# First weights ahead of x on one DMA queue, value weights on another, six dummy matmuls in place of seven

### What is the reference?

```python
# layer 0: x is (128, n) per image, n = 1024
phi, theta, g = w_phi @ x + b_phi, (w_theta @ x + b_theta).T, (w_g @ x + b_g).T
attn = softmax(theta @ phi, axis=-1)
x1 = (w_mask @ (attn @ g).T + b_mask) + x
# layer 1: q and k are two small convolutions with relu between them
q, k = w1b @ relu(w1a @ x1 + b1a) + b1b, w2b @ relu(w2a @ x1 + b2a) + b2b
out = x1 + x1 @ softmax(q.T @ k, axis=-1).T
```

### Which lines change?

The transfer of `w_first` moves from ACT's queue to SP's, ahead of the four quarters of x. The transfer of `w_value` moves from SP's queue, where it stood behind the first quarter of x, to ACT's. The number of dummy matmuls goes from seven to six.

```diff
-WARM_UP = 7
+WARM_UP = 6
...
         @block.sync
         def _(sp):
+            sp.dma_start(w_first[:, :], first_weights).then_inc(first_loaded, 16)
             for n in range(QUARTERS):
                 sp.dma_start(x_sb[:, quart(n)], x[:, quart(n)]).then_inc(x_loaded[n], 16)
-                if n == 0:
-                    sp.wait_ge(value_zeroed, 1)
-                    sp.dma_start(w_value[:VALUE_ROWS, :], value_weights).then_inc(value_loaded, 16)
...
-            act.dma_start(w_first[:, :], first_weights).then_inc(first_loaded, 16)
+            act.wait_ge(value_zeroed, 1)
+            act.dma_start(w_value[:VALUE_ROWS, :], value_weights).then_inc(value_loaded, 16)
             run(probs[0, 0][:, 0, 0:1], zeros[:, 0:1], ACT.Exp)
```

### Where does the old version spend its time?

The page is one execution under the profiler, slowest core; times in us unless marked ns, Lnnn a source line. Parts: engine busy times, 40 slices in busy tenths (PEclk is TensorE's granted clock), DMA queues, the critical chain, the costliest instruction groups (busy, mean ns, idle before and its releaser), DMA issues.

```text
span 67.9 us, 1290 instructions; the slowest of 8 cores (67.5 to 67.9 us)
## 1 busy us (share of the span) xinstructions
PE 64.4 (95%) x476; PEld 60.2 (89%) x476; DVE 42.9 (63%) x103; ACT 39.0 (57%) x85; POOL 8.0 (12%) x18
## 2 busy tenths in 40 slices
PE   5999999999999999999999999999999999999940
PEld 5979798899999999999998999899888999999930
DVE  1007699998996409980399548911997869957050
ACT  3508768285263486557785769678737656636300
POOL 6804254940000000000000000000000000000000
PEclk9999999999999999999999999999999999999997
DMA  0862480000000000000000000000000000022202
GB/s 0 157 152 80 104 321 0 0 0 0 10 0 0 0 0 0 0 0 10 5 5 0 0 0 0 0 10 0 0 0 0 0 0 0 0 81 83 77 0 77
DMA packets 1812, 1.99 MB, mean 29 GB/s; under 512 B 205, under 2 KB 1678, under 8 KB 1806
## 3 DMA queue, kind: packets, MB, share of 16 engines
q1 hardware_dynamic: 1662, 1.84, 9.3%
q10 hardware_dynamic: 144, 0.07, 0.5%
HBM read 1.38 MB, written 0.52 MB: 28 GB/s over the span
## 4 chain that ended last, share of the span: by engine, by line
PE 90%; DVE 6%; issue 0%
PE acc L458 39%; PE nat L394 10%; PE st L434 6%; PE st L430 6%; PE st L432 5%; PE nat L499 5%; PE acc L334 3%; PE post L405 3%; PE post L478 3%; PE nat L405 2%; DVE first_max L656 2%; PE post L458 2%; PE post L469 2%; PE post L350 1%; DVE phi_one L631 1%; DVE res L727 1%
## 5 line engine op out<-in xcount | busy, mean ns | idle before, releaser
L554 ACT ACTIVATE probs<-st 128x512 f32<-128x512 f32 x32 | 19.1, 597 | 12.9 <-PE st L432 8.0
L656 DVE TENSOR_REDUCE part_max<-nat 128x1 f32<-128x512 f32 x28 | 18.4, 686 | 2.3 <-PE nat L394 1.8
L458 PE MATMUL acc<-g_val,probs 128*128 128x129 f32 x128 | 17.1, 276 | 0.0
L458 PEld LDWEIGHTS acc<-g_val,probs 128*128 128x128 f32 x128 | 16.1, 191 | 0.6
L458 PE MATMUL acc<-v_val,probs 128*128 128x129 f32 x112 | 15.2, 275 | 0.0
L458 PEld LDWEIGHTS acc<-v_val,probs 128*128 128x128 f32 x112 | 13.9, 191 | 0.2
L430 PE MATMUL st<-theta,phi 128*128 128x256 f32 x32 | 9.1, 305 | 0.0
L432 PE MATMUL st<-theta_max,phi_one 65*128 65x256 f32 x30 | 7.9, 284 | 0.0
L434 PE MATMUL st<-q,k 128*128 128x256 f32 x32 | 7.1, 304 | 0.0
L394 PE MATMUL nat<-k,q 128*128 128x512 f32 x16 | 6.4, 445 | 0.0
L430 PEld LDWEIGHTS st<-theta,phi 128*128 128x128 f32 x32 | 6.1, 190 | 0.1
(11 more groups left out here) (91 smaller groups left out, 86.9 us busy)
## 6 DMA issues: line engine op xcount, KB each, us to landing
x_sb<-x_dram SPq DMA_DIRECT2D x4, 128.0 KB, 3.9
xt<-x_turned_dram SPq DMA_DIRECT2D x1, 512.0 KB, 3.7
out_dram<-res SPq DMA_DIRECT2D x3, 128.0 KB, 1.8
w_late<-late_dram SPq DMA_DIRECT2D x1, 192.0 KB, 3.8
out_dram<-res SPq DMA_DIRECT2D x2, 64.0 KB, 1.7
w_first<-w_dram ACTq DMA_DIRECT2D x1, 68.0 KB, 3.2
w_value<-value_dram SPq DMA_DIRECT2D x1, 65.0 KB
```

What stands on the lines that cost most here:

```text
L458: last = mm(sums_of(n, c), probs[t, u][:, i, chunk(c)], value[:, 2 * u + i, :], start=clears, stop=u == units[-1] and i == 1, skip_group_c ...
L554: run(probs[t, u][:, :, :], st[n % 2][:, :].rearrange("p (m n) -> p m n", m=2), ACT.Exp).then_inc(probs_ready, 1)
L656: vec.reduce_max(to, nat[NAT_RING["nat", n]][:, :], AX.X, negate=negate).then_inc(part_max_ready, 1)
```

### How fast was the old version?

| what | value |
|---|---|
| median of 3 runs | 71.36 us (71.53, 70.02, 71.36) |
| profiled execution's own time | 69.7 us |
| its span, slowest core | 67.9 us (cores 67.5 to 67.9) |
| granted TensorE clock, cores | 0.995 to 1.000 |
| PE busy | 64.4 us (95%) |
| PEld busy | 60.2 us (89%) |
| DVE busy | 42.9 us (63%) |
| ACT busy | 39.0 us (57%) |
| DMA, bytes moved | 1.99 MB |

### What was predicted before the run?

TensorE's chain was taken as the bound. The dummy's removal counted nothing and x's later landing 0.1 us, a sum of +0.1 us (error 0.3 us either way); the forecast was 71.3 us, range 69.8 to 71.9 us.

### Faster or slower?

The edit cost 4.6% of the run time.

The changed kernel is slower: 73.14 us in the median of 4 runs (72.88 to 73.71), against 70.69 us for the kernel before in 4 runs beside them. The ratio is 1.046, with a 95% interval of 1.036 to 1.057. It leaves out two of those runs of before, 71.36 and 71.53 us; against the mean of all four it is 3.5% more. In 6 of the 22 further runs of before that the experiments brought, one core of eight had a span over 1 us longer than the other seven. The profiled execution took 72.88 us, with a span of 71.1 us on its slowest core (67.9 us before).

What follows compares the result with a forecast made beforehand.

Steps and rivals of the forecast that it cites:

- the bound is TensorE's chain, and a shift at its start moves the end by as much: Whole kernel: TensorE holds 90% of the last chain; moving the first projection moves the end equally if later stages keep order.
- taking a dummy away alone gains nothing: Before the first projection: one dummy is 0.48 us; removing it only widens TensorE's idle time from 0.22 to about 0.7 us.
- x would land at 4.1 us: First quarter of x, issued behind the first weights at 1.12 us, expected to land at 4.1 us, 0.1 us later.
- the value weights on ACT's queue cost nothing: Value weights still follow the memset clearing their tile; no earlier wait was put down to them, so no cost was counted.
- The clock as the way to the slower side: TensorE's start: lower clock stays about ten more weight loads, 0.14 us each, 1.4 us in all, giving 72.8 us; chance 0.06.
- The spread of before: Whole-kernel times of before: three between 70.02 and 71.53 us, more apart than the change should move them.

### Why was the prediction wrong?

I predicted 71.3 us and no change that stands out, in a range of 69.8 to 71.9 us. The changed kernel took 73.14 us, 4.6% more than the kernel before (interval 3.6 to 5.7%).

The main cause is that TensorE starts its real work late, and with its clock still at the lower level, on some cores of almost every run, and the slowest of eight cores sets the time. In the profiled executions the slowest core's first projection began at 5.71 us in place of 4.03 us (1.68 us), and from there to the first exponential it took 6.50 us in place of 4.90 us (1.60 us); the span grew by 3.2 us. Both parts of the change do this: with the sixth dummy as the last and the queues untouched, the kernel took 2.3% more (interval 2.0 to 2.6%); with both transfers moved and the seventh dummy put back, 3.0% more (2.6 to 3.4%; 3.6% in the mean of its four runs). Core spans of 69.0 us or more, of 32 each, were 9, 14, and with both parts 28; before they were 6 of 176.

- **That the bound is TensorE's chain, and a shift at its start moves the end by as much.** Right. 1.68 and 1.60 us at the start are 3.28 us, and the span grew by 3.2 us.
- **That taking a dummy away alone gains nothing.** Right in sign, but what follows is the first step that failed: I priced the wider idle time, 0.22 to about 0.7 us, at nothing in the sum. It cost 2.3%, about 1.6 us. With only this dummy taken away, 9 of 32 core spans were 69.1 to 69.8 us, against 6 of 176 at 69.0 us or more with seven dummies and 0 of 80 with eight. On one such core the clock stayed at the lower level until past 8.4 us (two weight loads in 0.55 us), on a core with the same start it was up at 6.2 us (0.31 us), and the spans differed by 1.7 us. Another of the nine had its data late as well. Why one core misses the early rise and another with the same start does not stays open.
- **That x would land at 4.1 us.** This is the second step that failed, on five of eight cores, by over a microsecond. I took the time to landing of before, 3.1 us, and moved only the issue. With the weights ahead of it on its queue and the value weights on the other, the first quarter of x took 4.1 to 4.4 us on five of eight cores and landed at 5.3 to 5.6 us. With only the weights moved ahead it was 3.8 us on three of eight; in four profiled executions with x at the head of its queue it was 3.8 us at most, on one core of 32, and 3.5 us or less on the others. The earlier weights (2.7 us) were worth nothing, since the projection needs both.
- **That the value weights on ACT's queue cost nothing.** Right for the changed kernel, as far as its one trace goes: no core's weight loads wait for them. Elsewhere they can cost: with x and the first weights left as before and only the value weights moved, behind the first weights on ACT's queue, one core of eight waited 2.05 us for them.
- **The clock as the way to the slower side.** The mechanism was the right one, and its price, 1.4 us, near the 1.6 us found on the slowest core. That its time, 72.8 us, lies near the measured 73.14 us is partly luck: it left the late data out, and took as its base 71.36 us, a time of before that is itself 1.5 us above its usual one. What was wrong is the chance of 0.06. I thought of one core, on which it may happen or not; the metric is the worst of eight. If one core has a long span in 9 of 32 cases, as with six dummies alone, at least one of eight has it in 1 - (23/32)^8 = 93% of runs (an estimate that takes cores as independent), and it came in all four runs.
- **The spread of before.** I read three times between 70.02 and 71.53 us as noise that would hide the change. They were most likely the same effect: in 22 more runs of before, the 6 that took 71.22 to 71.75 us had one core each at 69.0 us or more, the other 16 took 69.65 to 70.15 us, and with an eighth dummy all 10 runs were between 69.75 and 70.23 us. For the 71.53 and 71.36 us runs themselves no core spans are known. The spread was a sign that the start stood at an edge.

The clock's part is shown from the other side too. With both transfers moved and eleven dummies in place of six, TensorE was busy until x had landed on seven of eight cores; the start was late on every core (5.28 to 5.62 us), but all 32 spans were at 68.3 to 69.7 us, and the loss fell from 4.6% to 2.0%. So about half of it, or a little more, was the clock and the rest the late start. The two don't add up: in one execution a core with x late alone was 1.1 us over an undisturbed one, a core with the clock late alone 2.2 us, and a core with both 2.4 us.

The low clock has a second form, which the changed kernel's core 0 shows. Its weight loads (start, us, engine, work):

```profile
2.83 0.55 PEld L497 LDWEIGHTS nat<-const-float32-0.0 128*128 128x128 f32 x2
5.64 0.30 PEld L332 LDWEIGHTS acc<-x_sb,w_first 128*128 128x128 f32 x2 [2.26 <-issue]
...
8.88 0.55 PEld L332 LDWEIGHTS acc<-x_sb,w_first 128*128 128x128 f32 x2
```

and its granted clock (columns: window, busy time of PE, PEld, DVE, ACT and POOL, granted clock, DMA share, GB/s):

```profile
4.50:7.50 3.00, 1.60 (x9) 1.42 (x10) 0.96 (x2) 1.04 (x3) 0.45 (x2) 1.00 0.32 111
7.70:11.00 3.30, 3.30 (x13) 2.71 (x12) 1.78 (x4) 1.43 (x4) 0.92 (x3) 0.50 0.63 209
11.20:12.00 0.80, 0.80 (x9) 0.76 (x8) 0.48 (x1) 0.62 (x2) 0.43 (x1) 1.00 0.00 0
```

The last two loads of the dummies took 0.55 us together, the lower level; the pair behind the wait for x took 0.30 us, the upper level (2.4 GHz). So by these loads the clock rose while TensorE stood idle or just before it did. From 7.7 to 11.0 us, with TensorE busy all the time, the granted clock is 0.50, which is the level of 1.2 GHz; from 11.2 us on it is back. The fall comes behind the idle time, while work is running. A mean clock of 0.976 marks such cores: 7 of 32 with the changed kernel, 4 of 32 with its seventh dummy put back, and none in any other kernel tried. The Trainium skill, page "TensorE: Matmul & The Clock Gate", section "HAM oscillation — how this bites in real kernels", describes a clock that falls over a wait for DMA, so that the next matmuls start at the lower level. Here a fall follows a wait for DMA too, but the first matmuls behind it still ran at the upper level and the fall came 2 us into the work; the measurement decides.

What makes the quarter of x late is only partly shown. Windows of the changed kernel's core 7, with the same columns as above:

```profile
1.00:2.00 1.00, 1.00 (x6) 1.00 (x7) 0.13 (x1) 0.22 (x1) 1.00 (x2) 1.00 0.17 37
2.00:3.00 1.00, 1.00 (x6) 1.00 (x6) 0.00 (x0) 1.00 (x1) 0.78 (x2) 1.00 0.48 120
3.00:3.50 0.50, 0.50 (x4) 0.38 (x2) 0.00 (x0) 0.26 (x2) 0.37 (x3) 1.00 1.97 223
3.50:4.50 1.00, 0.18 (x1) 0.00 (x0) 0.00 (x0) 0.00 (x0) 0.08 (x2) 1.00 0.22 70
4.50:5.50 1.00, 0.00 (x0) 0.00 (x0) 0.00 (x0) 0.00 (x0) 0.00 (x0) 1.00 0.53 183
```

By 3.5 us 37 + 120 + 223/2 = 269 kB had moved, as much as the first weights, the value weights and the first quarter of x hold together (261 KB, 267,000 bytes). Still that quarter landed at 5.6 us, behind a stretch of 1 us with only 70 GB/s. So the reason is not that too few bytes had moved by then. Some of them must have belonged to later quarters, with some of the first left behind; this is inferred, as the rows don't tell the transfers apart. A slow stretch is not peculiar to the new order either: on core 5 of the kernel before nothing moved from 3.5 to 4.0 us,

```profile
3.50:4.00 0.50, 0.50 (x4) 0.38 (x3) 0.00 (x0) 0.00 (x0) 0.08 (x2) 1.00 0.00 0
```

but its first quarter of x, issued at 0.74 us, had landed by 3.7 us. The Trainium skill, page "DMA: Bandwidth & Descriptors", section "Two DMAs through the same engine are not ordered", says that nothing orders transfers across the 16 DMA engines; the rows fit that, but don't show it. Why the rate falls, and why the first quarter of x is behind the slow stretch in this order, stays open.

### What carries over to other kernels?

Dummy matmuls before the first data are not only filler: on eight cores, one dummy fewer cost the metric 2.3% here. One more cost 0.2% against the runs of before without a long span, within the noise, and its mean over 10 runs, 70.00 us, was below that of all runs of before beside it, 70.31 us. A time to landing belongs to a place in the queue and its neighbours, and may move when they do; here the largest transfer that the first work needed was better left at the head. Where the times of the kernel before fall in two groups, look at each core's span before calling it noise: the change may move the odds between the groups.

### What was unexpected of the hardware?

- The clock rises at different moments on cores that run the same program. With almost equal starts (4.01 and 3.94 us) and idle times (0.63 and 0.56 us) it came past 8.4 us on one core and by 6.2 us on the other; and a core that idled 0.23 and then 0.88 us had it late, while one that idled 0.38 and 0.84 us had it by 5.0 us. It can also be up behind an idle time that it was not up before, and fall again 2 us into the work (two of eight cores of the changed kernel).
- The mean granted clock doesn't show it: a core with a span of 69.5 us read 1.000, although a pair of its weight loads at 8.39 us still took 0.55 us. The pairs of weight loads do show it: 0.55 us at the lower and 0.31 us at the upper level.
- The same transfer of 128 KB at the same place in the same queue took 2.5 to 4.4 us to landing on the eight cores of one execution.
